# Order of DVE's and ACT's work at the joint of two graph layers

### What does this kernel compute?

```python
# x: (4096, 128) f32; adj: (4096, 4096) f32 of zeros and ones, symmetric
def layer0(h, adj, W, a):                       # graph attention
    Wh = h @ W
    e = leaky_relu((Wh @ a1)[:, None] + (Wh @ a2)[None, :], 0.2)
    e = where(adj > 0, e, -9e15)
    return elu(softmax(e, axis=1) @ Wh)
def layer1(x, adj, W):                          # graph convolution
    d = sum(adj, axis=1) ** -0.5
    return ((adj * d[:, None] * d[None, :]) @ x) @ W.T
x = layernorm(x + layer0(x, adj, W0, a))
x = layernorm(x + layer1(x, adj, W1))
```

### What does the change do?

The last row group's residual, moments and shift are placed ahead of all late checks on DVE, and seven checks stand between its shift and its split (`high_part`). The counts of checks before each layer-1 group change from 24, 28, 32, 40, 48, 56, 64, 64 to 30, 32, 34, 42, 49, 56, 61, 64. The sums of the check counters move from after group 5 to after group 6. ACT widens seven tiles instead of four between `weigh` and `layer0_out` of the last group, and the three between `layer0_out` and `scale_y` are now the last two of group 0 and the first of group 1.

```diff
         def late_after(w):
-            return FIRST * LATE + w * LATE // 2 if w < 2 else (w + FIRST - 1) * LATE
+            return (30, 32, 34, 42, 49, 56, 61, 64)[w]
...
             weigh(U - 1)
-            for e in range(5, 9):
+            for e in range(5, 12):
                 expand(0, e)
             layer0_out(U - 1)
-            for e in range(9, 12):
-                expand(0, e)
-            scale_y(U - 1)
             for e in range(12, LATE_Y // EXP_TILES):
                 expand(0, e)
+            expand(1, 0)
+            scale_y(U - 1)
             for u in range(1, FIRST):
-                for e in range(LATE_Y // EXP_TILES):
+                for e in range(u == 1, LATE_Y // EXP_TILES):
                     expand(u, e)
...
             dve.wait_ge(mm_done, STEPS)
-            late_checks(0, 2)
             residual(w)
             moments(w)
-            late_checks(2, 3)
             layer0_shift(w)
-            late_checks(3, 5)
+            late_checks(0, 7)
             high_part(w)
-            late_checks(5, FIRST * LATE)
+            late_checks(7, late_after(0))
...
                 moments(U + w)
-                late_checks(min(late_after(w), U * LATE), min(late_after(w + 1), U * LATE))
-                if w == U - FIRST:
+                late_checks(late_after(w), late_after(w + 1))
+                if w == U - 2:
                     dve.wait_ge(late_checked, U * LATE)
```

### What does the profiler show before the change?

One profiled execution on the slowest core, in us unless ns is written; L12 is line 12 of the kernel. 1 busy time (PEld: TensorE's weight loads), 2 busy tenths in 40 slices (PEclk: granted clock), 3 DMA queues, 4 the chain that ended last, 5 costly groups with the idle time before them and its releaser, 6 DMA issues.

```text
span 462.0 us, 8652 instructions
## 1 busy us (share of the span) xinstructions
PE 412.8 (89%) x3060; PEld 385.0 (83%) x3060; DVE 384.2 (83%) x768; ACT 342.7 (74%) x587; POOL 111.9 (24%) x112
## 2 busy tenths in 40 slices
PE   3968999999999999999999999981999999999940
PEld 3967899899899899899899899970888688888930
DVE  1579999999999999999999999807786078999962
ACT  2568577597697697698688677392999999999910
POOL 0000003023023023023024114041200056566531
PEclk9979999999999999999999999996799999999995
DMA  7759966868968877778788693069899048999911
GB/s 269 294 207 358 331 243 223 292 203 341 337 204 338 322 255 297 289 273 300 267 301 315 228 321 137 28 223 391 268 392 366 39 147 301 323 347 352 355 48 44
DMA packets 35911, 122.09 MB, mean 264 GB/s; under 512 B 4288, under 2 KB 4960, under 8 KB 35616
## 3 DMA queue, kind: packets, MB, share of 16 engines
q1 hardware_dynamic: 33328, 112.93, 68.1%
q0 software_dynamic: 2496, 8.65, 4.8%
q10 hardware_dynamic: 48, 0.02, 0.0%
HBM read 113.18 MB, written 8.40 MB: 263 GB/s over the span
## 4 chain that ended last, share of the span: by engine, by line
DVE 34%; PE 31%; issue 14%; ACT 9%; DMA 5%; POOL 4%; DVEq 1%; SPq 1%; POOLq 0%
PE acc L467 23%; DVE marks L793 14%; DVE blk L886 11%; ACT wide L672 8%; DMA feat<-in_adj 3%; PE tb L402 3%; DVE stats L938 3%; POOL blk L766 2%; DVE h L994 2%; PE acc L415 2%; POOL rstd L720 2%; PE acc L505 1%; DMA adjT<-in_x 1%; DVE mv L943 1%; PE tb L392 1%
## 5 line engine op out<-in xcount | busy, mean ns | idle before, releaser
L467 PE MATMUL acc<-feat,blk 128*128 128x129 f32 x2048 | 246.0, 277 | 8.5 <-DVE blk L886 8.5
L467 PEld LDWEIGHTS acc<-feat,blk 128*128 128x128 f32 x2048 | 235.9, 192 | 13.7 <-DVE blk L886 12.4
L886 DVE SCALAR_TENSOR_TENSOR blk<-r_row,q_col,tb 128x512 f32<-128x512 f32 x256 | 177.5, 741 | 3.8 <-PE tb L402 1.7
L505 PE MATMUL acc<-wide,y_sb 128*128 128x512 f32 (+1 forms) x576 | 123.5, 374 | 11.7 <-ACT wide L672 11.7
L568 ACT ACTIVATE adj<-chunk 128x1024 uint8<-128x1024 f32 x128 | 133.4, 1046 | 0.4 <-ACT adjT L597 0.4
L505 PEld LDWEIGHTS acc<-wide,y_sb 128*128 128x128 f32 x576 | 100.3, 192 | 32.4 <-ACT wide L672 14.1
L672 ACT CAST wide<-adjT 128x1024 fp32r<-128x1024 uint8 x128 | 122.6, 1047 | 0.4 <-PE acc L505 0.4
L604 ACT COPY adjT<-tb 128x512 int32<-128x512 int32 x64 | 36.6, 580 | 69.5 <-DVE blk L886 69.2
L793 DVE SCALAR_TENSOR_TENSOR marks<-chunk 128x1024 uint8<-128x1024 f32 x64 | 82.1, 1282 | 0.1
L793 DVE SCALAR_TENSOR_TENSOR marks<-feat 128x1024 uint8<-128x1024 f32 x39 | 49.6, 1272 | 15.5 <-DMA feat<-in_adj 12.2
L402 PE MATMUL tb<-eye,adj 128*128 128x128 f32 x256 | 39.0, 277 | 0.0
(11 more groups left out here) (81 smaller groups left out, 189.4 us busy)
## 6 DMA issues: line engine op xcount, KB each, us to landing
chunk<-in_adj SPq DMA_DIRECT2D x128, 512.0 KB, 5.2
feat<-in_adj SPq DMA_DIRECT2D x39, 512.0 KB, 5.6
adj<-in_adj SPq DMA_DIRECT2D x25, 512.0 KB, 5.5
y_scratch<-yp POOLq DMA_DIRECT2D x8, 512.0 KB, 7.0
adjT<-in_x SPq DMA_DIRECT2D x4, 512.0 KB, 6.0
x<-in_x SPq DMA_DIRECT2D x8, 256.0 KB, 7.4
x_scratch<-x POOLq DMA_DIRECT2D x8, 256.0 KB, 2.8
y_sb<-y_scratch SPq DMA_DIRECT2D x1, 2048.0 KB, 8.8
```

The costliest lines, as they stand in the source:

```text
L467: last = pe.matmul(sums[:, a // 2, a % 2, :], blk[:, k % RING, a * P:(a + 1) * P], feat[:, k, 0:F + 1], start=(k == 0 and a % 2 == 0), sto ...
L505: last = pe.matmul(acc[:, bank, rows], y_sb[:, t, part, :], wide_at(n, half)[:, t % group, :], start=(t == 0 and part == 0), stop=(t == JB ...
L886: dve.scalar_tensor_tensor(blk[:, k % RING, :], r_row[:, par, :], q_col[:, k:k + 1], tb_byte[:, k // QUAD % BANKS, :, k % QUAD], ALU.max, ...
```

### What were the times without the change?

| quantity | value |
| --- | --- |
| time, median of three runs | 464.31 us (463.65 to 465.54) |
| profiled execution, its own time | 463.77 us |
| span of its profile | 462.0 us |
| busy PE / DVE / ACT / POOL | 412.8 / 384.2 / 342.7 / 111.9 us |
| L672, ACT widens (128 of them) | 122.6 us, 1047 ns each |
| L505, PE multiplies in layer 1 | 123.5 us |

### What did the forecast say?

The prediction took ACT's widening and TensorE's multiplies as the bound behind the joint, and a tail of residuals, checks and POOL work as second term. Gains of 8.6 + 7 - 3.4 = 12.2 us gave 452.1 us, range 449.3 to 456.3 us.

### Faster or slower?

Run time went down by 3.6%.

| quantity | before | after |
| --- | --- | --- |
| time, median (range) | 464.06 us (463.65 to 465.54) | 447.52 us (446.7 to 448.52) |
| ratio, 95% interval | | 0.9644 (0.9621 to 0.9666) |
| profiled execution, its own time / span | 463.77 / 462.0 us | 446.7 / 444.9 us |
| busy ACT L672 (128) | 122.6 us | 122.6 us |
| last residual of layer 1 (second half of group 7) | 451.94 us | 434.89 us |

The kernel is faster by 16.5 us, and by more than was forecast: 452.1 us was said, with a lower end of 449.3 us. The work is the same; what is gone is waits, and a part of the length of some POOL instructions.

A forecast was written before the change was run, and what follows sets the result against it.

The forecast's parts named there:

- the two gains: At the joint 8.6 us from ACT's stream; in the tail 7 us from fewer late checks, less 3.4 us given back.
- The stream that was said to set the span: Behind the joint, ACT widening adjacency tiles and TensorE multiplying each run almost without a gap to the end.
- second term: The tail: checks moved ahead of layer 1 bring group 6's residual 7 us earlier, with 3.4 us given back.
- The joint, forecast 8.6 us: DVE's residual starts some 6.5 us earlier, the shift comes near 314, and ACT's 8.75 us wait nearly goes: 8.6 us gained.
- Six more checks ahead of layer 1 would just fit: They fit, at about 1.3 us each, in DVE's 16.15 us idle before the first layer-1 residual; loads barely fast enough.
- The path in which that check comes late and leaves about 456 us: A late thirtieth check delays the first layer-1 residual and takes most of the tail's gain: about 456 us.
- Later checks removed, forecast 7 us: Groups 0 to 2 stay paced by POOL; then 1, 1 and 3 fewer checks bring group 6's residual 7 us earlier.
- Given back at the end, forecast 3.4 us: Group 6's POOL work overlaps three checks, so 5.8 us behind its residual grows to about 9: 3.4 us lost.
- The path to a loss: Seven checks before the last row group's split make the last y tiles late; TensorE's stream stops, leaving 465 us.

### Why was the prediction wrong?

The direction and the two gains that it counted held; the time came out 4.6 us below the 452.1 us that were forecast and 1.8 us below the range. The main cause of the measured 16.5 us is two gains of about equal size: ACT's lost wait at the joint, and a shorter chain from the first residual of layer 1 to the last. Each was seen alone on the chip: with the new order at the joint alone the kernel took 456.33 us, with the new table of checks alone 456.4 us, against 464.23 us.

- **The stream that was said to set the span: right only to the first layer-1 residual.** The prediction let one stream set it to the end: ACT widens tiles and TensorE multiplies them. In the kernel before, the last of these multiplies ended at 442.98 us, and the last residual started at 451.94 us. From the first residual on, the chain of DVE's residuals and checks and POOL's outputs set the end. The prediction did price that chain, as its second term.
- **The joint, forecast 8.6 us: right.** The prediction said that ACT's 8.75 us wait for the last row group's shift came from two checks that DVE made ahead of the residual. The wait is gone, and the first layer-1 residual came 8.83 us earlier, counted from the end of layer 0. Most of it is DVE's order: with ACT's old order put back and DVE's new one kept, ACT waited 1.38 us and the residual came 1.6 us later than in the changed kernel. The shift was there at 312.55 us, earlier than the forecast 314 us, in part because POOL's root ran with no check beside it (1.02 us in place of 1.94).
- **Six more checks ahead of layer 1 would just fit: right.** The thirtieth check ended at 357.8 us and DVE still idled 3.97 us before the first residual. The path in which that check comes late and leaves about 456 us did not occur.
- **Later checks removed, forecast 7 us: this is the step that failed.** It took the residuals of groups 0 to 2 to stay paced by POOL at the old step, so that removing two checks from each of the first two groups would bring nothing. They did stay paced by POOL, but POOL's own length was not fixed. Its output for a group fell from 3.82 to 1.90 us once all but 0.27 us of the checks was gone from beside it, and the step fell from 8.81 to 6.88 us, twice: 3.85 us that the sum did not have. Holding the two checks back so that they ran beside the output brought it back to 3.67 us, while the root before it, freed of them, fell from 1.96 to 1.03 us; the step became 7.72 us. The kernel then took 448.42 us.
- **The steps of groups 3 to 5, which those 7 us did count, gave 6.2 us.** The chain had caught up with the stream: the residual of group 6 started 0.11 us behind TensorE's projection, 0.69 us after POOL's output had ended. With the checks of groups 0 and 1 held back, which made the chain later, the step from group 5 to 6 took 9.77 us and not 10.42.
- **Given back at the end, forecast 3.4 us: too much.** Its own figures, 5.8 us growing to about 9, make 3.2 us. With three checks beside group 6's POOL work the step to group 7 took 8.11 us in place of 5.82, a loss of 2.3 us, and here too TensorE's projection ended last.
- **The path to a loss did not occur.** It was that seven checks ahead of the last row group's split make the last tiles of y late. POOL issued the last load of y at 332.82 us, 2.4 us earlier than before, and no wait of TensorE for it shows in the trace.

In sum: 8.8 + 3.85 - 0.1 (the unchanged step from group 2 to 3) + 6.2 - 2.3 = 16.5 us, against 8.6 + 7 - 3.4 = 12.2 us.

The slower clock of TensorE is not a cause. In the kernel before, TensorE had little to do while ACT waited, and its granted clock averaged 0.71 of full speed from 312 to 320 us and 0.62 from 320 to 332 us, between its levels of 1.2 and 2.4 GHz; in the changed kernel it is 1.00 in both. But ACT's widening, which paces the stream there, first waited for TensorE at 379.19 us before and 369.79 us after (0.4 us each), in both behind the first layer-1 residual, and the shift of 8.83 us is ACT's lost wait to within 0.1 us.

The end is now shared. In the kernel before, TensorE's last multiply of tiles:

```profile
440.83 2.15 PE L505 MATMUL acc<-wide,y_sb 128*128 128x256 f32 x16
```

and in the changed kernel its last projection, which waits for ACT's copy of the last sums:

```profile
434.04 0.71 PE L518 MATMUL tb<-wpair,blk 128*128 128x128 f32 x4 [0.29 <-ACT blk L681]
```

The projection ends at 434.75 us, and DVE's last residual starts at 434.89 us, right behind its work on the first half of group 7. Taking more checks out of the tail would win next to nothing unless the stream also ended earlier; this was not run.

### What carries over to other kernels?

At a joint between stages, look at what an in-order engine does ahead of the one result on which the stalled stream hangs: here two checks that had to wait for DMA cost the stream most of 8.8 us. A step "paced by" another engine is not a constant: ask what runs beside that engine, since taking the neighbour's work away can shorten the very step that was taken as a floor. When work is moved out of a tail, count its DVE time and what its overlap costs the other engine, step by step, and see where two paths to the end then meet.

### What did the runs show of the hardware?

POOL's instructions grew while DVE's checks ran beside them. A root of 128x4 elements took 1.03 us alone and 1.96 us beside checks. Four output instructions of 128x128 took 1.75 us alone (group 6 of the kernel before), 1.90 us with the last 0.27 us of a check beside them, 3.7 to 3.8 us with two checks, and 4.75 us with checks all along. Beside these short instructions a check mostly went from 1.23 to 1.28 us only. Beside a longer one it lost as well. Behind the joint of the changed kernel, POOL's subtraction of 128x512 elements started while a check ran and took 2.20 us in place of 1.26, and the next check started before the subtraction had ended:

```profile
323.50 2.20 POOL L737 TENSOR_TENSOR yp<-he,yp 128x512 f32<-128x512 f32 x1 [2.53 <-DVE yp L958]
...
324.65 2.12 DVE L792 SCALAR_TENSOR_TENSOR marks<-adj 128x1024 uint8<-128x1024 f32 x1
```

The Trainium skill, page "SBUF — State Buffer", section "Who interferes with whom", states that a DVE instruction with two SBUF inputs contends with a GpSimd instruction that reads SBUF. The same page, section "SBUF: two separate sides", states that whichever of the two starts first gets the shared pair of ports for its whole instruction. The trace agrees: the check reads its piece twice from SBUF, and one output instruction takes 0.45 us at its shortest and up to 1.41 us beside a 1.23 us check. No run here rules out another cause of the same slowing; a check with a single SBUF input, which was not run, would test it.
